# Unread matmuls between the scan and the attention of a fused transformer block: moved from one wait to three others

## The diff under test

Of the twelve unread matmuls in front of the last transpose five are left. Fourteen are added behind the last projection of queries and keys, eighteen behind the values of the first head, and sixteen once in the attention, behind the first two scores and ahead of the first transposed weights.

```diff
@@ -1626,6 +1626,8 @@
                         nc.tensor.matmul(bank[t % 2][:], sq[:, head, q], sk[:, head, :],
                                          start=False, stop=True).then_inc(s["s_mm"], 1)
                     i = t - WEIGHTS_AFTER
+                    if first and i == 0:
+                        keep_clock(16)
                     if i < UNITS and (not first or i >= 0):
                         pe.wait_ge(s["s_exp"], base + i + 1)
@@ -1687,7 +1689,7 @@
             project(bank[6][:, 0:256], 0, KNOWN - 1)
             zero_outputs()
-            keep_clock(12)
+            keep_clock(5)
             pe.wait_ge(s["x2_ready"], 1)
@@ -1696,9 +1698,11 @@
             pe.wait_ge(s["xlo_ready"], 1)
             project(bank[6][:, 256:512], 0, KNOWN).then_inc(s["qk_mm"], 1)
+            keep_clock(14)
             transpose_head(0, 0)
             transpose_head(0, 1)
             values(0)
+            keep_clock(18)
             for hp in range(PAIRS):
```

## What the kernel has to compute

```python
def step(buf, q_i):                                   # 448 times, one after the other
    ki = jnp.concatenate([buf, jnp.zeros((B, 1, D), feature.dtype)], axis=1)
    scores = jnp.einsum('bwd,d->bw', q_i[:, None, :] * ki, w2_w) + w2_b[0]
    alpha = jax.nn.softmax(scores, axis=1)
    v_i = jnp.einsum('bwd,bw->bd', ki, alpha)
    return (jnp.concatenate([buf[:, 1:, :], v_i[:, None, :]], axis=1), v_i)
...
q = _rope(jnp.einsum('bsd,hdp->bhsp', x, Wq))
k = _rope(jnp.einsum('bsd,hdp->bhsp', x, Wk))
gv = _gate(x, Wsel_v)                                 # sigmoid, the two largest of 8 kept
v = jnp.einsum('bsd,bhse,hedp->bhsp', x, gv, Wv)
att = jax.nn.softmax(jnp.einsum('bhsp,bhtp->bhst', q, k) / np.sqrt(P), axis=-1)
o = jnp.einsum('bhst,bhtp->bhsp', att, v)
go = _gate(x, Wsel_o)
return jnp.einsum('bhsp,bhse,hepd->bsd', o, go, Wo)
```

## Baseline

| | |
|---|---|
| time, median of 3 runs | 714.85 us |
| profiled execution: its span on the slowest core | 712.9 us |
| spans of the eight cores | 710.6 to 712.9 us |
| mean granted TensorE clock of the cores | 0.990 to 0.995 |
| busy in the whole span: PE, DVE, ACT, POOL | 596.5, 645.4, 516.2, 311.5 us |
| scan's last column step to first scores of the attention | about 454.3 to 471.7 us |

### Its profile

How to read it: one execution, slowest core, us unless ns; L and a number is a source line. 1 busy time by engine, 2 the same in 40 slices (tenths; PEclk the granted TensorE clock), 3 DMA queues, 4 the chain that set the end, 5 groups by cost and what they waited for, 6 DMA issues and landing times.

```text
span 712.8 us, 18188 instructions; the slowest of 8 cores (710.6 to 712.9 us)
## 1 busy us (share of the span) xinstructions
PE 596.5 (84%) x3997; PEld 477.9 (67%) x3997; DVE 645.4 (91%) x5456; ACT 516.2 (72%) x2194; POOL 311.5 (44%) x590
## 2 busy tenths in 40 slices
PE   4466657899986789997679999779999999999996
PEld 2344445666654566665456666658999999999986
DVE  2799999999999999999999999789888888888866
ACT  2788888788887888888778888446576676675742
POOL 1454453667664266666426666425304214215001
PEclk9999999999999999999999999979999999999998
DMA  4122217000000000000000000000000000000000
GB/s 108 32 75 75 61 30 252 1 3 2 1 2 1 3 1 2 2 2 2 2 0 2 2 2 2 1 1 1 2 1 1 2 1 1 1 2 2 1 2 16
DMA packets 5819, 12.53 MB, mean 18 GB/s; under 512 B 976, under 2 KB 2640, under 8 KB 5584
## 3 DMA queue, kind: packets, MB, share of 16 engines
q1 hardware_dynamic: 5712, 11.37, 5.8%
HBM read 11.10 MB, written 0.26 MB: 16 GB/s over the span
## 4 chain that ended last, share of the span: by engine, by line
DVE 55%; PE 37%; POOL 3%; issue 2%; ACT 2%; DMA 1%; POOLq 0%; DVEq 0%; ACTq 0%
DVE terms L1009 10%; PE bank L1279 9%; DVE terms L976 9%; DVE bank L986 8%; PE bank L1585 8%; DVE k_scores L1001 7%; PE bank L1612 6%; DVE terms L989 6%; DVE terms L996 5%; DVE coeffs L1014 4%; PE bank L1625 2%; PE bank L1626 2%; PE bank L1392 2%; PE bank L1539 2%; PE bank L1443 2%
## 5 line engine op out<-in xcount | busy, mean ns | idle before, releaser
L1372 PE MATMUL bank<-base_scores,raw 32*32 32x31 f32 (+15 forms) x896 | 131.2, 230 | 85.0 <-DVE raw L996 69.4
L1372 PEld LDWEIGHTS bank<-base_scores,raw 32*32 32x32 f32 x896 | 79.2, 135 | 157.8 <-DVE raw L996 141.3
L714 ACT ACTIVATE bank<-k_scores,shift 32x32 f32<-32x32 f32 x448 | 140.0, 313 | 53.2 <-DVE k_scores L1001 38.9
L723 ACT ACTIVATE k_scores<-bank,coeffs 32x31 f32<-32x31 f32 (+1 forms) x448 | 121.4, 271 | 16.2 <-PE bank L1372 5.9
L1009 DVE CUSTOM_DVE_ANT_0 terms<-k_scores,bank 32x32 f32<-32x32 f32 x446 | 113.5, 254 | 1.6 <-ACT k_scores L723 0.4
L1001 DVE SCALAR_TENSOR_TENSOR k_scores<-bank,score,shift 32x1 f32<-32x1 f32 x447 | 91.0, 204 | 0.0
L976 DVE CUSTOM_DVE_ANT_0 terms<-k_scores,bank 32x32 f32<-32x32 f32 x447 | 88.7, 198 | 0.0
L989 DVE CUSTOM_DVE_ANT_0 terms<-k_scores,bank 32x32 f32<-32x32 f32 x447 | 80.2, 179 | 0.0
L450 POOL TENSOR_TENSOR vm<-vm 128x256 f32<-128x256 f32 (+1 forms) x32 | 19.1, 597 | 132.3 <-DVE vm L1112 131.0
L996 DVE CUSTOM_DVE_ANT_0 terms<-coeffs,bank 32x32 f32<-32x32 f32 x448 | 76.3, 170 | 0.0
L865 ACT COPY pT<-bank 128x512 f32<-128x512 f32 x64 | 37.4, 585 | 53.6 <-PE bank L1279 53.3
(11 more groups left out here) (254 smaller groups left out, 1729.1 us busy)
## 6 DMA issues: line engine op xcount, KB each, us to landing
wraw<-in_wsplit SPq DMA_DIRECT2D x21, 256.0 KB, 2.8
wo<-in_wo SPq DMA_DIRECT2D x1, 4096.0 KB, 17.3
rows<-in_rows SPq DMA_DIRECT2D x1, 320.0 KB, 4.9
xs<-in_x SPq DMA_DIRECT2D x1, 256.0 KB, 3.6
w<-in_w SPq DMA_DIRECT2D x1, 256.0 KB, 5.8
out<-probs SPq DMA_DIRECT2D x2, 128.0 KB, 1.8
attn_rows<-in_attn_rows SPq DMA_DIRECT2D x1, 128.0 KB, 4.6
wsel<-in_wsel SPq DMA_DIRECT2D x1, 128.0 KB, 4.7
```

What stands on the lines that cost most here:

```text
L714: nc.scalar.activation(by_slot(e_row[n % 2]), row(m, u), ACT.Exp, bias=shift[:, n % 2:n % 2 + 1], scale=-1.0, accum_out=z_row[n % 2]).then ...
L723: nc.scalar.activation(key_block(m)[:, u, after(u):], column_bank[:, 0:ROWS - after(u)], ACT.Identity, scale=coeffs[:, m % 2, 1, c:c + 1]) ...
L1372: nc.tensor.matmul(column_bank[:, 0:ROWS - after(u)], raw[:, n % 4, 0:1].to_broadcast([KEYS, KEYS]), base_scores[:, m % 2, after(u):ROWS], ...
```

## Measured

About level: a run takes 0.19% less time than it did.

The kernel takes 713.19 us after the change (median of 19 runs, 712.60 to 713.57) against 714.62 us before (19 runs, 713.47 to 715.65). The ratio is 0.9981, with a 95% interval of 0.9974 to 0.9987: faster by 1.43 us, or 0.19%. The spans of the profiled execution went from 710.6 - 712.9 us to 710.0 - 711.3 us on the eight cores; the slowest is now core 1, where it was core 7.

What follows compares the result with a forecast made beforehand. TensorE was taken as late up to the last tile's transpose, VectorE's list as the limit behind the projection. 714.85 - 1.3 gave 713.5, with a tenth for the clock 713.4 us, range 712.2 to 715.0.

Steps and rivals of the forecast that it cites:

- The front term: Ahead of the last tile's transpose: taking seven unread matmuls out, 0.21 us each, starts it 1.5 us earlier.
- 0.1 to 0.2 us given back: Behind the last tile's transpose: the projection falls nearer to TensorE's slow stretch, which costs 0.1 to 0.2 us.
- The added matmuls fit into the waits: Three gaps behind the transpose: fourteen take 1.7 us against 1.90, eighteen 2.2 in about that, sixteen 1.9 during maximum and exponential.
- The kept clock is worth only some tenths: Behind the gap: clock kept at 2.4 GHz instead of 1.2; with VectorE the limit, worth only some tenths.
- a tenth in the sum: The amount counted for the clock kept at 2.4 GHz: from 713.5 to 713.4 us.
- The way to the other side: TensorE slow all through: 48 unread matmuls take 10 us, first transposed weights about 4 us late, end near 718 us.
- 1.3 us net: From the last transpose to the attention: 1.5 us gained by the removal, less 0.1 to 0.2 us, plus or minus little.
- within 0.2%: Whole kernel: time within 0.2% of the kernel before, chance 0.40.
- over 0.2%: Whole kernel: faster by over 0.2%, chance 0.50; slower by over 0.2% had 0.10.

## Afterwards

### Why the prediction was right, and where a term was off

The main cause of the 1.43 us is that seven unread matmuls no longer stand in TensorE's queue in front of a transpose whose input is ready. On the slowest core twelve took 2.56 us and five take 1.07. With this removal alone the kernel ran 1.04 us faster, with the whole change 1.37 us, on the same chip. Before the change this slowest core had no TensorE backlog behind the gated values (the next projection still waited 0.24 us for its operand), so on it the kept clock had nothing to gain there.

- **The front term, 7 x 0.21 = 1.5 us.** It held on the core whose profile it was read from: from the normalized tile to its low part 3.31 us before, and 1.82 after on most cores. It was too large for the average core. Before, this stretch took 2.20 to 3.31 us, because on some cores part of the twelve already ran at 0.12 us each; the mean fell by 1.08 us (2.85 to 1.77). The prediction took one core's rate for that of all. In the display the twelve take 2.91 us on the slowest core and 1.89 on the quickest. The spans of all executions bear this out. With the seven taken out and nothing added the mean core's span fell by 0.95 us (712.07 to 711.12), the slowest core's by 1.16 (713.05 to 711.89).
- **0.1 to 0.2 us given back, because later work falls into the slow stretch.** This was the right mechanism. The stretch behind, from the low part of the tile to the low part of the keys, grew by 0.13 us in the mean (6.03 to 6.16). On the chain of the slowest core it was more, 0.27 us: there the two matmuls of the gate logits take 1.14 instead of 0.86 us.
- **The added matmuls fit into the waits.** They did, with 0.30, 0.18 and 0.19 us of wait left on the slowest core. Of the three gaps only the first, 1.90 us, was read from a trace; the second was put at about 2.2 us and the third given no length, and before the change the waits there were 1.41 and 1.23 us. The gaps held their groups because the work ahead of them now ran at the fast rate. The margin is small, and it depends on the rate: with no unread matmul in front, TensorE became fast later, on one core the fourteen took 2.99 us, and VectorE waited 0.74 us for what stood behind them.
- **The kept clock is worth only some tenths, since VectorE's list is the limit; a tenth in the sum.** The added groups alone gave 0.40 us by the medians, with an interval that includes zero (0.9987 to 1.0005), and the whole change lies 0.33 us below the removal alone, with intervals that overlap. For the mean core the tenth was right (0.10 us of its span both times); for the slowest core, which makes the time, it was too small (0.40 and 0.25 us of its span). The step that failed is that VectorE is the limit all through: it is so, together with GpSimd at the end, only up to the third gated value, 10.07 us from the first keys with and without the clock. Behind it, with the seven taken out and nothing added, TensorE's backlog at 1.2 GHz delays the projection of the next pair on five of eight cores: it comes 1.38 to 1.61 us after the gated value's start instead of 0.74. Where the clock is kept the rest of the kernel takes 0.21 us less in the mean (232.17 and 231.96). In the profiled executions none of this fell on the slowest core, so that it explains the slowest core's tenths is argued.
- **The way to the other side: all unread matmuls at 0.21 us, and 718 us.** It did not come: behind the last projection they start 0.12 us apart. Its own terms, 1.5 us gained and 4 lost, also give 717.4 and not 718. It is no fancy, though: with none in front of the transpose, fourteen of them ran at 0.21 us on one core.

For the slowest core the two terms missed in opposite directions: taking the seven out was put at 1.3 us net and gave 1.04 in time, the clock was put at 0.1 and gave 0.3 to 0.4. So the forecast gain of 1.4 us came closer to the measured 1.43 than its parts deserve; that is luck. The 0.2 us between 713.4 and 713.19 are the starting point, which was 714.85 then and 714.62 here. The measured gain, 0.19%, falls just within the band "within 0.2%", to which the prediction gave 0.40, and not the "over 0.2%" with its 0.50.

One observation bears on all of this. TensorE's rate changed at different moments on different cores of one run: before the change the granted clock between 466 and 470 us was 1.00 on four cores and 0.57 to 0.77 on the other four, with the same work at nearly the same time. These are cores 0 and 3:

```profile
466.00:470.00 4.00, 1.78 (x11) 1.32 (x11) 3.78 (x9) 2.91 (x5) 0.00 (x0) 1.00 0.00 0
466.00:470.00 4.00, 3.25 (x11) 2.43 (x11) 3.78 (x10) 2.20 (x5) 0.00 (x0) 0.57 0.00 0
```

The Trainium skill, "TensorE: Matmul & The Clock Gate", section "What's actually happening", says that the array has two rates, that its activity decides between them, and that the moment of the change varies since the measuring runs free of the kernel's start. The trace agrees that there are two rates and that the moment varies, with those eight cores; no run here shows why it varies.

### What to carry to other kernels

Unread work that is to keep TensorE fast goes behind what the others wait for, into a wait that the trace shows, and is sized to end before the wait does at the rate that TensorE has there; in front of a critical instruction every one of them counts in full once the operand is ready. Taking all of them out was not better here than leaving five (713.75 against 713.49 us, intervals that overlap), because TensorE then reached its fast rate later. Ask first which engine's list is the limit: here twice the TensorE rate gave nothing from the first keys to the third gated value, until TensorE's backlog reached the path. And read such a stretch on all cores, since the slow ones set the time and may run the same instructions at another rate.

### What the runs showed of the hardware

**The recorded clock can be wrong up to its first change.** In the profiled execution after the change seven cores record 1.00 from the start and core 6 records 0.50 until between 460 and 461 us, over 6 us after the scan's last step; its mean is 0.685 where the others have 0.998. Yet it was not slower: its span of 710.0 us is the shortest. Here is core 6, two stretches:

```profile
300.00:450.00 150.00, 126.98 (x742) 91.83 (x740) 149.11 (x1730) 122.77 (x639) 84.81 (x165) 0.50 0.01 2
460.00:462.00 2.00, 1.88 (x12) 1.68 (x12) 0.35 (x1) 0.53 (x2) 0.55 (x1) 0.80 0.00 0
```

And core 1, whose record says 1.00 for the same work with the same busy time:

```profile
300.00:450.00 150.00, 127.02 (x742) 91.87 (x742) 149.12 (x1728) 122.73 (x639) 85.11 (x166) 1.00 0.01 2
```

Matmuls of 256 columns that follow each other start 0.21 to 0.22 us apart on both in the last us of the scan (450 to 454 us) and 0.12 us apart on both behind the last projection. So TensorE ran at its 1.2 GHz level there, by the equal busy times through the 150 us ahead of it too, and the 1.00 of seven cores is not to be believed; the distances of starts are. A core's mean granted clock counts the scan as it was recorded, so 0.990 and 0.998 do not say that the scan ran fast. The Trainium skill, "TensorE: Matmul & The Clock Gate", section "Seeing it yourself", calls these events unreliable. The trace agrees, with 0.50 and 1.00 recorded for equal busy times.

**Without the unread matmuls in front, TensorE reached its fast rate later.** With none in front of the transpose TensorE rested for 0.53 us there, and on the slowest core the last projection and all fourteen unread matmuls still ran 0.21 us apart, up to 467.26 us; with five in front, they ran at 0.12 us from 463.66 us on, on the slowest core. With none the way from the tile's to the keys' low part took 6.55 to 7.27 us on six cores and 6.01 on two; with five it took at most 6.51 on the sixteen cores of two profiles. Whether it is the rest or the missing work that counts, the runs do not separate.
